# Causal attention: the mask of the maxima added by VectorE, and products with the values in pairs of steps

## What was changed

The mask matmul goes; `late` becomes 128 x 512 in float32, with zeros ahead of the triangle. On tiles that reach the diagonal VectorE does one `tensor_tensor_reduce`: it adds `late` to the bank, writes the sum back into the bank, scales it by -1 and keeps the minimum, starting from 3e38; other tiles keep `tensor_reduce`. The copies of `late` and of the identity that ScalarE rounded for TensorE go. The probabilities get a third buffer, in the place where the incoming tokens lay; these now come into the tile `xn` and are normalised in place. ScalarE's step n waits for the products of step n-3. `mix` runs for two steps in a row after each even step, and in quads 1 and 2 the last pair of a unit runs within step 0 of the next one; the turning, copying and normalising of the second half of such a quad move one step later.

```diff
@@ -31,6 +31,7 @@
 OFFS = (-2, -1, 0, 1, 2)
 PAD = 2
 MASKED = -1e30
+NO_SCORE = 3e38
 QUADS, SLOTS, QPAIRS = 4, 2, 2
 ALIBI = 4
 WINDOW, SIGMA, PERIOD = 5, 2.0, 401.0
@@ -87,7 +88,8 @@
                 for part in range(2):
                     for row, pair in ((2 * part, (halves[part][h], i)), (2 * part + 1, (-i, halves[part][h]))):
                         alibi[0, slot, row, quad, p], alibi[1, slot, row, quad, p] = pair
-    late = np.where(f[None, :] > f[:, None], np.float32(MASKED), np.float32(0.0))
+    late = np.zeros((P, G), np.float32)
+    late[:, G - P:] = np.where(f[None, :] > f[:, None], np.float32(MASKED), np.float32(0.0))
     return {
         "ident": np.eye(P, dtype=np.float32),
         "hmask": hmask,
@@ -1429,8 +1431,9 @@
         ident, banks = k.ident, k.banks
-        x_in, x_out = k.x[:, 0:BT, :], k.x[:, BT:2 * BT, :]
-        prob = k.x[:, 2 * BT:, :].rearrange("p t e -> p (t e)").rearrange("p (a h n) -> p a h n", a=2, n=G)
+        PROBS = 3
+        x_out = k.x[:, 0:BT, :]
+        prob = k.x[:, BT:, :].rearrange("p t e -> p (t e)").rearrange("p (a h n) -> p a h n", a=PROBS, n=G)
         ROWS = P // SLOTS
         HEADS = SLOTS * QPAIRS
@@ -1438,7 +1441,7 @@
         w_hi, w_lo = sb("d_w_hi", [P, 4, KT, E], F32R), sb("d_w_lo", [P, 4, KT, E], F32R)
         keys, queries = sb("d_keys", [P, QUADS, HEADS, S], F32R), sb("d_queries", [P, QUADS, QPAIRS, S], F32R)
-        ident_r, late = sb("d_ident_r", [P, P], F32R), sb("d_late", [P, P], F32R)
+        late = sb("d_late", [P, G])
         value = sb("d_value", [P, BT, H, D + 1])
         scratch = nc.dram_tensor("d_scratch", [B, 2, 2, E, S], F32).ap()
@@ -1461,7 +1464,6 @@
         raw = x_out.rearrange("p (m a) e -> p m a e", a=KT)
-        late_raw = context[:, 0, 0:P]
         rows = sb("d_rows", [2 * SLOTS * ALIBI * QUADS * QPAIRS, S], F32R)
         rows_raw = prob[:, 0, 0:S // G].rearrange("p h n -> p (h n)")
@@ -1510,6 +1512,10 @@
         def is_first(b):
             return isinstance(b, int) and b == 0
+        def ends_late(quad):
+
+            return quad in (1, 2)
+
         def schedule(eng, project_qk, project_v, attend, finish, settle):
@@ -1567,10 +1573,10 @@
                 def project_qk(b):
                     if is_first(b):
-                        sp.dma_start(grouped(x_in), tokens_of(b)).then_inc(s_x_in, 16)
+                        sp.dma_start(grouped(xn), tokens_of(b)).then_inc(s_x_in, 16)
                         sp.dma_start(rows_raw, consts["alibi"].rearrange("a s r q p n -> (a s r q p) n"))\
                           .then_inc(s_rows_raw, 16)
-                        sp.dma_start(late_raw, consts["late_key"]).then_inc(s_late, 16)
+                        sp.dma_start(late[:], consts["late_key"]).then_inc(s_late, 16)
                         for m in range(4):
                             sp.dma_start(raw[:, m], weights[m].rearrange("(a p) i -> p a i", p=P)).then_inc(s_w, 16)
                     for n in range(8):
@@ -1592,8 +1598,8 @@
                 def attend(unit, ahead, turned, norm, settled):
                     if norm is not None:
-                        wait_before(sp, s_xn, BT * norm)
-                        sp.dma_start(grouped(x_in), tokens_of(norm)).then_inc(s_x_in, 16)
+                        wait_before(sp, s_qk_lo, 8 * norm)
+                        sp.dma_start(grouped(xn), tokens_of(norm)).then_inc(s_x_in, 16)
                     if unit is not None and unit[1] == 2:
                         sp.dma_start(grouped(x_out), tokens_of(unit[0])).then_inc(s_x_out, 16)
                     if turned is not None:
@@ -1683,7 +1689,7 @@
                     if is_first(b):
                         pe.wait_ge(s_v_out, 4)
                         pe.wait_ge(s_ones, 1)
-                        pe.wait_ge(s_const, 4)
+                        pe.wait_ge(s_const, 2)
                         pe.wait_ge(s_rows, 16 * SLOTS * (2 + S // (QUADS * P)))
                 def turn(b, quad, qg):
@@ -1724,16 +1730,11 @@
                         if not (isinstance(i, int) and i < BANKS):
                             pe.wait_ge(s_reduced, i - BANKS + 1)
                         out = banks[:, MAX_BANK + (HEADS * n + h) % BANKS, :]
-                        on_diagonal = c * G + width == (t + 1) * P
-                        last = pe.matmul(out[:, 0:width], queries[:, mquad, h // SLOTS, t * P:(t + 1) * P],
-                                         keys[:, mquad, h, c * G:c * G + width], start=True, stop=not on_diagonal,
-                                         skip_group_check=True)
-                        if on_diagonal:
-                            last = pe.matmul(out[:, width - P:width], ident_r[:], late[:], start=False, stop=True,
-                                             skip_group_check=True)
-                        last.then_inc(s_m, 1)
-
-                    def mix(n):
+                        pe.matmul(out[:, 0:width], queries[:, mquad, h // SLOTS, t * P:(t + 1) * P],
+                                  keys[:, mquad, h, c * G:c * G + width], start=True, stop=True).then_inc(s_m, 1)
+
+                    def mix(n, quad=unit and unit[1]):
+                        u = 4 * unit[0] + quad
                         qg, kt = S_STEPS[n]
                         at = first_query(n)
                         if kt >= GT * qg:
@@ -1749,12 +1750,12 @@
                                 pe.wait_ge(s_ctx, 2 * u)
                         for h in range(HEADS):
                             last = pe.matmul(banks[32 * h:32 * h + D + 1, PV_BANK + qg, at:G],
-                                             value[:, kt, quad * HEADS + h, :], prob[:, n % 2, h, 0:G - at],
+                                             value[:, kt, quad * HEADS + h, :], prob[:, n % PROBS, h, 0:G - at],
                                              start=kt == 0, stop=kt == GT * (qg + 1) - 1)
                         last.then_inc(s_pv, 1)
                     for n in range(STEPS):
-                        if n == 2 and unit is not None and quad:
+                        if unit is not None and quad and n == 2 + ends_late(quad - 1):
                             turn(b, quad - 1, 1)
                         if n == 5 and turned is not None:
@@ -1771,9 +1772,14 @@
                                 scores(n, h)
                             if ahead is not None:
                                 maxima(n, h)
-                        if unit is not None and n:
+                        if unit is not None and n == 0 and ends_late(quad - 1):
+                            mix(STEPS - 2, quad - 1)
+                            mix(STEPS - 1, quad - 1)
+                        if unit is not None and n and n % 2 == 0:
+                            mix(n - 2)
                             mix(n - 1)
-                    if unit is not None:
+                    if unit is not None and not ends_late(quad):
+                        mix(STEPS - 2)
                         mix(STEPS - 1)
                 def finish(b, more):
@@ -1811,9 +1817,6 @@
                     act.wait_ge(s_ones, 1)
                     act.activation(ones, value[0:2].rearrange("r t h c -> r (t h c)")[:, 0:QUADS * P], ACT.Copy)\
                        .then_inc(s_const, 1)
-                    act.wait_ge(s_late, 16)
-                    act.activation(late[:], late_raw, ACT.Copy).then_inc(s_const, 1)
-                    act.activation(ident_r[:], ident[:], ACT.Copy).then_inc(s_const, 1)
                     for m in range(4):
                         act.wait_ge(s_w_turned, m + 1)
                         for kt in range(KT):
@@ -1875,11 +1878,11 @@
                         for h in range(HEADS):
                             i = HEADS * n + h
                             act.wait_ge(s_s, SCORES * u + i + 1)
-                            if h == 0 and not (isinstance(u, int) and u == 0 and n < 2):
-                                act.wait_ge(s_pv, STEPS * u + max(n - 1, 0))
-                            act.activation(prob[:, n % 2, h, 0:G - at], banks[:, S_BANK + i % BANKS, 0:G - at], ACT.Exp)\
+                            if h == 0 and not (isinstance(u, int) and u == 0 and n < PROBS):
+                                act.wait_ge(s_pv, STEPS * u + n + 1 - PROBS)
+                            act.activation(prob[:, n % PROBS, h, 0:G - at], banks[:, S_BANK + i % BANKS, 0:G - at], ACT.Exp)\
                                .then_inc(s_exp, 1)
-                        if n == 0 and quad:
+                        if quad and n == 0 + ends_late(quad - 1):
                             mixed_out(b, quad - 1, 1)
                         if n == 5:
                             mixed_out(b, quad, 0)
@@ -1912,7 +1915,7 @@
                 def token_stats(b, t):
                     if t == 0:
                         wait_before(dve, s_x_in, 16 * b + 16)
-                    dve.bn_stats(stats[:, t, :], x_in[:, t, :]).then_inc(s_stat, 1)
```

(20 more changed lines are left out.)

## The computation

```python
scores = jnp.einsum('bhqd,bhkd->bhqk', q, k) / jnp.sqrt(jnp.float32(HD))
rel = (jnp.arange(s)[None, :] - jnp.arange(s)[:, None]).astype(jnp.float32)
m = alibi_slopes(H)[:, None, None]
scores = scores - (m * rel)[None]
causal_mask = jnp.tril(jnp.ones((s, s), dtype=bool))
scores = jnp.where(causal_mask[None, None], scores, -jnp.inf)
attn = jax.nn.softmax(scores, axis=-1)
out = jnp.einsum('bhqk,bhkd->bhqd', attn, v)
```

## The kernel as it stood

| what | value |
|---|---|
| median of 3 runs | 1775.18 us (1771.87 to 1781.15) |
| the profiled execution, span | 1772.3 us |
| mean granted TensorE clock | 0.904 |
| TensorE matmul, busy | 1474.0 us (83%) |
| VectorE, busy | 1150.7 us (65%) |
| ScalarE, busy | 797.5 us (45%) |
| GpSimd, busy | 566.8 us (32%) |
| mask products (line 1732) | 512, 123.0 us, 241 ns each |
| weight loads of the mask products | 512, 101.2 us, 198 ns each |
| products for the maxima (line 1728) | 768, 282.9 us |
| products for the scores (line 1715) | 768, 294.3 us |
| maxima by VectorE (line 1993) | 512 and 256, 270.5 and 112.4 us |

### Profiler output for the unedited kernel

The page is one execution under the profiler, slowest core; times in us unless marked ns, Lnnn a source line. Parts: engine busy times, 40 slices in busy tenths (PEclk is TensorE's granted clock), DMA queues, the critical chain, the costliest instruction groups (busy, mean ns, idle before and its releaser), DMA issues. The chain is left out here.

```text
span 1772.3 us, 28367 instructions
## 1 busy us (share of the span) xinstructions
PE 1474.0 (83%) x8601; PEld 1072.0 (60%) x8601; DVE 1150.7 (65%) x2445; ACT 797.5 (45%) x1509; POOL 566.8 (32%) x765
## 2 busy tenths in 40 slices
PE   2887887757897999935989998999899998558997
PEld 2464545435686888924656665666666664346776
DVE  4678878673344666453977766776777671256886
ACT  2333333213454333221156655665566667445552
POOL 1341516044212555460112222222222223214664
PEclk9888878767898999967799999999999999858999
DMA  4000000009760000049424523452353210040001
GB/s 142 0 1 1 1 0 0 1 1 182 145 149 1 1 24 24 36 94 178 81 76 83 99 38 122 62 100 38 120 81 57 45 43 2 24 145 1 25 24 48
DMA packets 87544, 101.57 MB, mean 57 GB/s; under 512 B 51840, under 2 KB 66608, under 8 KB 85872
## 3 DMA queue, kind: packets, MB, share of 16 engines
q1 hardware_dynamic: 68314, 90.55, 22.1%
q10 hardware_dynamic: 17910, 8.67, 2.5%
q0 software_dynamic: 1184, 0.70, 0.6%
HBM read 68.82 MB, written 29.36 MB: 55 GB/s over the span
## 5 line engine op out<-in xcount | busy, mean ns | idle before, releaser
L1880 ACT ACTIVATE x<-banks 128x512 f32<-128x512 f32 (+3 forms) x768 | 337.7, 495 | 236.7 <-PE banks L1715 232.2
L1993 DVE TENSOR_REDUCE d_top<-banks 128x1 f32<-128x512 f32 (+3 forms) x512 | 270.5, 583 | 90.5 <-PE banks L1732 61.4
L2097 POOL TENSOR_SCALAR_AFFINE_SELECT x<-x 128x128 f32<-128x128 f32 x512 | 147.7, 292 | 559.2 <-ACT x L1880 547.9
L1715 PE MATMUL banks<-d_queries,d_keys 128*128 128x512 f32 (+3 forms) x768 | 294.3, 392 | 23.6 <-ACT x L1880 13.5
L1728 PE MATMUL banks<-d_keys,d_queries 128*128 128x512 f32 (+3 forms) x768 | 282.9, 377 | 22.1 <-DMA d_queries<-d_scratch 12.1
L1715 PEld LDWEIGHTS banks<-d_queries,d_keys 128*128 128x128 f32 x768 | 143.8, 190 | 136.4 <-ACT x L1880 101.9
L1728 PEld LDWEIGHTS banks<-d_keys,d_queries 128*128 128x128 f32 x768 | 151.9, 198 | 53.2 <-DVE d_top L1993 26.6
L1751 PE MATMUL banks<-x,d_value 128*17 128x512 f32 (+3 forms) x1536 | 161.2, 491 | 1.1 <-POOL x L2097 0.9
L1993 DVE TENSOR_REDUCE d_top_late<-banks 128x1 f32<-128x512 f32 (+3 forms) x256 | 112.4, 486 | 39.6 <-PE banks L1732 37.8
L1732 PE MATMUL banks<-d_late,d_ident_r 128*128 128x128 f32 x512 | 123.0, 241 | 0.0
L2439 POOL TENSOR_TENSOR f_square<-f_relu 128x512 f32<-128x512 f32 x64 | 85.4, 1359 | 84.5 <-ACT f_relu L2316 84.3
(11 more groups left out here) (358 smaller groups left out, 3496.3 us busy)
## 6 DMA issues: line engine op xcount, KB each, us to landing
d_keys<-d_scratch SPq DMA_DIRECT2D x93, 128.0 KB
d_queries<-d_scratch SPq DMA_DIRECT2D x93, 128.0 KB
x<-residual SPq DMA_DIRECT2D x8, 1024.0 KB, 7.6
d_scratch<-d_part_hi SPq DMA_DIRECT2D x32, 256.0 KB, 2.2
d_scratch<-d_part_lo SPq DMA_DIRECT2D x32, 256.0 KB, 3.1
c_raw_b<-in_L_ffn_fc_B_dram SPq DMA_DIRECT2D x20, 256.0 KB, 5.6
c_raw_a<-in_L_ffn_fc_A_dram SPq DMA_DIRECT2D x20, 256.0 KB, 3.7
x<-in_L_attn_x_dram SPq DMA_DIRECT2D x4, 1024.0 KB, 8.9
```

What stands on the lines that cost most here:

```text
L1715: pe.matmul(banks[:, S_BANK + (HEADS * n + h) % BANKS, 0:G - at], keys[:, quad, h, kt * P:(kt + 1) * P], queries[:, quad, h // SLOTS, qg * ...
L1880: act.activation(prob[:, n % 2, h, 0:G - at], banks[:, S_BANK + i % BANKS, 0:G - at], ACT.Exp)\
L1993: dve.tensor_reduce(out, banks[:, MAX_BANK + (HEADS * n + h) % BANKS, 0:width], AX_X, ALU.max, negate=True)\
L2097: pool.affine_select(out=tri, in_=tri, pattern=[[1, P]], compare_op=ALU.is_ge, fill=0.0, base=0, channel_multiplier=-1).then_inc(s_causal, 1)
```

## Forecast, written ahead of the run

It took TensorE as the attention's bound: 61 us from masks and 8 to 16 from switches made 69 to 77, less 20 set aside, a gain of about 52. Forecast 1723 us, between 1690 and 1775.

## On the chip

Run time went up by 1.7%.

The changed kernel takes 1804.72 us (median of 4 runs, 1798.97 to 1805.99), against 1776.22 us for the kernel before on the same chip: 1.0167 times as long, 95% interval 1.0139 to 1.0196. It is slower by 28.5 us, where the prediction had it faster by 52.

A forecast was written before the change was run, and what follows sets the result against it.

The forecast's parts named there:

- TensorE is the bound.: Causal attention: TensorE sets the time, busy 154.06 of 160 us, against VectorE's 113.75 and ScalarE's 101.66.
- 512 masks are 61 us.: Mask products of the maxima: each costs about 0.12 us of TensorE's stream, so dropping 512 saves 61 us.
- Pairing saves 8 to 16 us of switches.: Products with the values in paired steps: 80 fewer switches in 16 units, 0.1 to 0.2 us each, save 8 to 16 us.
- 20 us aside: Taken back from the gain for VectorE's higher share, bursts meeting rings of three banks, and longer stretches without scores: 20 us.
- The fused instruction runs at the reduction's pace.: VectorE's masked maxima: fused add and minimum taken near the reduction's 681 ns at 512 columns, so VectorE's work hardly grows.
- rise to 80%: VectorE's share of the attention was to rise from 71% to about 80%.
- The rival of an instruction at half pace: Fused instruction at half the reduction's pace: 250 us more VectorE work, kernel near 1850 us; chance of any slower time 0.12.
- left it at 2.4 GHz: TensorE's clock in the attention: granted clock read as 1.00, so 2.4 GHz, with no term for a change.

## Review

### Why the prediction was wrong

The main cause: the order of TensorE's work. With the products with the values put back after every step, and everything else of the change kept, the kernel took 1774.53 us instead of 1804.72, so the pairing costs 30.2 us. The kernel before took 1774 to 1776 us beside them. The prediction had a gain of 52 us; it got a loss of 28.5. By parts, the masks gave 15.3 us for 61 expected, VectorE's instruction took 13.5, and the pairing took 30.2 where it was to give 8 to 16.

- **"TensorE is the bound."** This was the step that failed first. It was read from a busy share of 96% in the attention, but a matmul that waits for its bank is recorded longer and leaves few gaps in that record. TensorE worked through one in-order stream for two consumers, with three PSUM banks each. In the wide steps VectorE takes 0.60 us for one maximum and ScalarE 0.50 for one exponential, where TensorE needs 0.46 us for the pair of products that feeds them. In a step of 512 columns with its products with the values TensorE has 2.8 us of work, VectorE 2.4 and ScalarE 2.0: near enough that the order decides which of them waits. With two steps of scores in a row VectorE came to set the pace in the second of them, with a pair of products each 0.60 us.
- **"512 masks are 61 us."** The prediction took 0.12 us a mask, from the distance between two products with and without a mask between them, 0.58 and 0.46 us. That was rightly read, but at 0.58 us TensorE kept VectorE's 0.60, and without the mask it waits for VectorE instead. With the mask products left out and nothing in their place, the kernel before fell by 15.3 us, to 1759.67. In the widest steps VectorE's eight reductions took 4.34 us with and without them. Of the 16 units, each of one batch and four heads, the seven at full clock in both kernels gained 1.4 to 2.1 us each, at which pace 16 would gain some 30; two others lost 3.2 us each, with 6.8 us at the lower clock for none.
- **"Pairing saves 8 to 16 us of switches."** The switch itself is there: two steps of products take 1.84 us in a row and 1.96 apart. But the term had the wrong sign, since what stood between the products was left out. Even steps let TensorE's products with the values overlap ScalarE's exponentials and VectorE's maxima. In pairs, ScalarE runs dry for 1.9 us and VectorE for 1.4, and in the next two steps TensorE waits for VectorE. With the pairing alone, and the masks as before, the kernel took 1795.12 us, 20 us more than the kernel before; with no mask in either order the difference was 25.7 us. Part of it is a plain wait: no products are left between the exponentials of step 5 and the transposes of step 6, and TensorE's products stood idle there for ScalarE's copy, 15.8 us in 16 gaps. With the transposes one step later that wait was gone, and 7.5 us with it, loosely measured. The prediction set 20 us aside for bursts that meet rings of three banks and for the longer stretches without scores. That names the mechanism, and its size was far too small.
- **"The fused instruction runs at the reduction's pace."** Nearly: at 512 columns a pass of 722 ns and a read of 142 ns for 681 ns, one every 0.65 us for one every 0.60, the bank back 0.11 us later. It cost 13.5 us in the order of before (1773.13 against 1759.67 without any mask), and 19.4 us in pairs (1804.72 against 1785.33 with no mask at all). So moving the mask came to nothing: 15.3 us off TensorE, 13.5 us onto VectorE, 1773.13 us together, 0.9991 of before (0.9973 to 1.0009). VectorE's share in the attention was to rise to 80% and stayed at 67% (433 of 646 us before, 451 of 675 after). The rival of an instruction at half pace did not come true.
- **The clock.** The prediction left it at 2.4 GHz. In the attention 17 us were at 1.2 GHz before and 63 after. Two kernels with 38 us of it each, one with pairs and one without, still lay 21.5 us apart in this stretch, so the pairs lose time by themselves. But about half of the loss, 15.3 us, lies in three of the 16 units, and these have 35 us at the lower clock for 0.7 with products after every step. What the clock costs by itself, how the loss divides between the wait for the transposes, the uneven steps and the clock, and what the last pair of quads 1 and 2 in the next unit adds stays open.

### What to carry to other kernels

Where one in-order engine feeds two others through short rings, a busy share near 100% does not say that it is the bound: compare the distance of its instructions in a step with what its consumers take for one. Here TensorE needed 0.46 us for a pair, ScalarE 0.50 for its part and VectorE 0.60, so work taken off TensorE turned in part into waiting. Work that is put between bursts of feeding can hide the consumers' time; gathering it to save 0.12 us a switch undid that with three banks a ring. Deeper rings were not tried. And each half of a change should be priced alone, as here one came to nothing and the other lost 30 us.

### What the runs showed of the hardware

- `tensor_tensor_reduce` with one operand and the result in PSUM and the other in SBUF takes 722, 591, 461 and 300 ns for 512, 384, 256 and 128 columns, and 142 ns for the read of the accumulator, which overlaps the next one; `tensor_reduce` takes 681, 548, 423 and 292 ns.
- In the changed kernel TensorE's clock fell to 1.2 GHz about the second of two idle stretches of 0.84 and 1.03 us, 3 us apart, in an engine otherwise at work. With the products after every step the same unit has idle stretches of 0.84, 0.48 and 1.43 us and kept 2.4 GHz, so idle time alone does not tell when it falls.
- With less work on TensorE the clock was lower, in the same order of work: over the whole launch 0.891 to 0.894 in four runs without the mask products and 0.895 to 0.909 in fourteen with them; in the attention, by one profile each, a mean of 0.97 and 0.99.
